# Graph attention on one core: TensorE's work as a loop of eight steps at fixed addresses, features through memory

**Profiler page.** The page is one execution under the profiler, slowest core; times in us unless marked ns, Lnnn a source line. Parts: engine busy times, 40 slices in busy tenths (PEclk is TensorE's granted clock), DMA queues, the critical chain, the costliest instruction groups (busy, mean ns, idle before and its releaser), DMA issues. The chain is left out here.

```text
span 2862.8 us, 116735 instructions
## 1 busy us (share of the span) xinstructions
PE 2599.8 (91%) x49801; PEld 2060.8 (72%) x49801; DVE 2206.0 (77%) x8059; ACT 1564.1 (55%) x1622; POOL 153.6 (5%) x266
## 2 busy tenths in 40 slices
PE   4589999899988988989989989969999999999999
PEld 4589999899988988989988989834444444444444
DVE  5789899899889889989989989977555556555554
ACT  3489888878878878978978989822000000000000
POOL 1100100000000100101100000000000000000000
PEclk9799999999999989999999999989999999999999
DMA  7765545545535535545545410020000000000000
GB/s 110 87 75 45 73 43 57 72 44 55 73 37 58 69 42 58 50 64 59 49 65 59 37 33 18 4 86 1 1 1 0 0 0 1 25 5 30 0 29 15
DMA packets 59505, 116.66 MB, mean 41 GB/s; under 512 B 6816, under 2 KB 16032, under 8 KB 59040
## 3 DMA queue, kind: packets, MB, share of 16 engines
q0 software_dynamic: 36864, 67.13, 27.1%
q1 hardware_dynamic: 22176, 42.54, 4.3%
HBM read 302.45 MB, written 8.52 MB: 109 GB/s over the span
## 5 line engine op out<-in xcount | busy, mean ns | idle before, releaser
L565 ACT ACTIVATE MK<-SN,TB 128x1024 fp8e5<-128x1024 f32 x1328 | 1415.3, 1138 | 259.2 <-PE acc L502 213.6
L502 PE MATMUL acc<-X,MK 128*128 128x66 f16 x32768 | 1416.9, 195 | 80.9 <-issue 69.3
L502 PEld LDWEIGHTS acc<-X,MK 128*128 128x128 fp8e5 x32768 | 1343.6, 98 | 94.9 <-issue 94.0
L502 PE MATMUL acc<-X,AU 128*128 128x99 f16 x8192 | 1018.2, 213 | 46.3 <-DVE MK L633 13.1
L842 PE MATMUL sum<-ED,HS 128*128 128x512 fp8e5 x4096 | 891.5, 380 | 1.0 <-issue 0.5
L985 DVE TENSOR_SCALAR ED<-PK 128x128 uint16 (+1 forms) x4096 | 463.3, 189 | 373.0 <-PE sum L842 372.9
L842 PEld LDWEIGHTS sum<-ED,HS 128*128 128x128 f16 x4096 | 400.7, 98 | 480.8 <-issue 6.3
L618 DVE TENSOR_SCALAR MK<-SN,NT 128x1024 fp8e5<-128x1024 f32 x720 | 521.2, 748 | 88.0 <-DMA SN<-srow 55.1
L502 PEld LDWEIGHTS acc<-X,AU 128*128 128x128 fp8e5 x8192 | 528.5, 99 | 44.5 <-issue 43.7
L631 DVE TENSOR_TENSOR MK<-MK,AU 128x1536 uint16<-128x1536 uint16 x512 | 487.9, 953 | 75.7 <-ACT MK L565 74.6
L122 POOL DMA_DIRECT2D CA<-in_adj x256 | 152.5, 597 | 1473.7 <-PE PKP L137 1443.8
(11 more groups left out here) (115 smaller groups left out, 640.5 us busy)
## 6 DMA issues: line engine op xcount, KB each, us to landing
CA<-in_adj POOLq DMA_DIRECT2D x256, 256.0 KB, 5.2
SN<-srow SPq DMA_DIRECT2D x32, 512.0 KB, 5.5
PK<-in_x SPq DMA_DIRECT2D x8, 512.0 KB, 10.7
XG<-in_x SPq DMA_DIRECT2D x8, 512.0 KB, 4.1
x<-XG SPq DMA_DIRECT2D x8, 512.0 KB, 5.1
H1T<-x SPq DMA_DIRECT2D x8, 512.0 KB, 6.4
XL<-x SPq DMA_DIRECT2D x16, 256.0 KB, 3.1
out<-XL SPq DMA_DIRECT2D x16, 256.0 KB, 3.0
```

The lines of the kernel that those rows point to most:

```text
L502: return pe.matmul(acc[:, bank, col:col + width], lhs, rhs, start=first, stop=last, skip_group_check=True)
L565: c = act.activation(MK[:, n % SLOTS, h, :], SN[:, h, :], ACT.Relu, bias=TB[:, n, h:h + 1], scale=BIG, saturate=False)
```

**Timings so far.**

| what | before |
|---|---|
| median of 3 runs (lowest to highest) | 2858.78 us (2848.18 to 2860.65) |
| the profiled execution's own time, and its span | 2864.6 us, 2862.8 us |
| TensorE matmul busy | 2599.8 us (91%), 49801 matmuls |
| VectorE busy | 2206.0 us (77%) |
| ScalarE busy | 1564.1 us (55%) |
| attention's matmuls, masks and edges (L502) | 32768 and 8192 of them |
| packing matmuls (L137) | 4096 |
| graph matmuls of 128x512 (L842) | 4096, 891.5 us busy |
| queue q1 (all hardware-issued transfers) | 42.54 MB, 4.3% of 16 engines' span |
| queue q8, instructions | 388 packets, 6.36 MB |

**Reference program.**

```python
h = relu(layernorm(x))
h = einsum('ni,hid->hnd', h, W)                     # 4 heads of 32
energy = leaky_relu(s_src[:, :, None] + s_dst[:, None, :], 0.2)
attention = softmax(where(adj > 0, energy, -9e15))
x = x + einsum('hij,hjd->hid', attention, h)        # heads side by side
h = relu(layernorm(x))
for w_self, w_neigh in layers:                      # two graph layers
    h = relu(h @ w_self.T + (adj @ h) @ w_neigh.T)
x = x + h
```

**Modification.**

`X` becomes a tile of the input stage alone, cut in four quarters of 16 blocks instead of by head; each quarter is stored to memory as it is done, and the attention stage loads it back, four blocks at a time, into a ring of eight blocks, once per group. TensorE's program for a group becomes an inner hardware loop of eight passes; a pass is eight steps (640 attention matmuls, in two halves of four steps with the edge matmuls first) and, in groups 0 to 6, 64 packing matmuls in the middle. As the body is the same in every pass, no matmul may start a bank afresh; each group first clears the seven banks with matmuls of zeros. The mask slots go from four to eight, the scores `SN` get a second buffer, and the copies out of the banks move behind the fourth step's masks. ScalarE, VectorE and SyncE have their groups written out instead of looped.

```diff
-EARLY = 1
+MASKS = 8
+EARLY = 3
+TURN = 2 * CHUNK
 # input stage
+            for k in range(HEADS):
+                sp.wait_ge(lo_done, 2 * k + 2)
+                sp.dma_start(xs_dram[4 * k:4 * k + 4].rearrange("m p x -> p m x"),
+                             X[:, 16 * k:16 * k + 16].rearrange("p (m n) i h x -> p m (n i h x)", n=CHUNK)).then_inc(xs_out, 16)
             sp.wait_ge(sr_out, 32)
+            sp.wait_ge(xs_out, 64)
...
-                act.copy(X[:, :, 0, h, c * HC:(c + 1) * HC], FULL[:, j % 2]).then_inc(hi_done, 1)
+                act.copy(X[:, 16 * k:16 * k + 16, 0, :, c * HC:(c + 1) * HC], FULL[:, j % 2]).then_inc(hi_done, 1)
...
 # attention stage
-        MK = sb("MK", [P, SLOTS, HEADS + 1, GW], F8)
-        SN = sb("SN", [P, HEADS, GW], F32)
+        MK = sb("MK", [P, MASKS, HEADS + 1, GW], F8)
+        SN = sb("SN", [P, 2, HEADS, GW], F32)
+        X = sb("XR", [P, TURN, 2, HEADS, 2 * HC], F16)
+        ZERO = sb("ZERO", [P, 512], F16)
...
+            def load_sources(m):
+
+                if m > 1:
+                    sp.wait_ge(masks_free, MASKS + CHUNK * (m - 1))
+                sp.dma_start(X[:, m % 2 * CHUNK:m % 2 * CHUNK + CHUNK].rearrange("p n i h x -> p (n i h x)"),
+                             xs_dram[m % (NB // CHUNK)]).then_inc(x_in[m % 2], 16)
...
-            group(0, {**PACK_AT, **PACK_LATER})
-            with nc.tensor.Fori(1, OCT - 1) as g:
-                group(g, {**PACK_AT, **PACK_FIRST})
-            group(OCT - 1, {})
+            def turn(i, packs):
+                for c in range(2):
+
+                    pe.wait_ge(unpacked, i * (2 * PLANES) + PLANES * (c + 1))
+                    pe.wait_ge(x_in[c], i * 16 + 16)
                     pe.sem_inc(waited, 1)
+                    for s in range(CHUNK * c, CHUNK * c + CHUNK):
+                        for k in range(PLANES):
+                            mm = edges_of(s, k)
+                    mm.then_inc(edges_done, 1)
+                    for s in range(CHUNK * c, CHUNK * c + CHUNK):
+                        pe.wait_ge(masks_ready, i * TURN + (s + 1))
+                        pe.sem_inc(waited, 1)
+                        for k in PLANE_ORDER:
+                            mm = heads_of(s, k)
+                            mm.then_inc(masks_free if k == PLANE_ORDER[-1] else plane_done, 1)
+                    if c == 0 and packs:
+                        for o in range(8):
+                            packing.pack(pe, i + PLANES, o)
+            def clear(g):
+
+                pe.wait_ge(ev_dve, g * 5 + 5)
+                pe.sem_inc(waited, 1)
+                for bank in range(ACC_BANKS):
+                    pe.matmul(acc[:, bank, :], ZERO[:, 0:P], ZERO[:], start=True, stop=False, skip_group_check=True)
+            with nc.tensor.Fori(0, OCT - 1) as g:
+                clear(g)
+                with nc.tensor.Fori(0, NB // TURN) as j:
+                    turn(g * (NB // TURN) + j, True)
+            clear(OCT - 1)
+            with nc.tensor.Fori(NB // TURN * (OCT - 1), NB // TURN * OCT) as i:
+                turn(i, False)
```

More of the change, by code:

```diff
@@ L68 @@
 ACC_BANKS = 7
[L74 to L81, removed]
+TURN = 2 * CHUNK
+KEEP_AT = {TURN * m + TURN - 1: m for m in range(PLANES)}
+PLANE_ORDER = (6, 7, 0, 1, 2, 3, 4, 5)
 EP = 12
@@ L144, in keep, with input_stage @@
         act.copy(self.PK[:, ds(u, 1), :, ds(word, 8)].squeeze(1), self.PKP[:]).then_inc(self.pk_ready, 1)
-def input_stage(nc, mem, packing, x, W, a, ident, srow_dram):
-    X, TB, NT, AB, MEAN, HMAX = mem["X"], mem["TB"], mem["NT"], mem["AB"], mem["MEAN"], mem["HMAX"]
+def input_stage(nc, mem, packing, x, W, a, ident, srow_dram, xs_dram):
+    TB, NT, AB, MEAN, HMAX = mem["TB"], mem["NT"], mem["AB"], mem["MEAN"], mem["HMAX"]
     with ExitStack() as ctx:
@@ L157, in input_stage @@
         XQ = space[:, 0:NB * D].rearrange("p (q d) -> p q d", d=D)
-        FULL = space[:, NB * D:NB * D + 2 * NB * HC].rearrange("p (i q c) -> p i q c", i=2, c=HC)
+        FULL = space[:, NB * D:NB * D + 2 * NB * HC].rearrange("p (i q h c) -> p i q h c", i=2, h=HEADS, c=HC)
+        X = sb("X", [P, NB, 2, HEADS, 2 * HC], F16)
         HF = sb("HF", [P, NB, PC], F32)
@@ L200, in input_stage @@
         lo_done, mean_ps, largest = sem("lo_done"), sem("mean_ps"), sem("largest")
+        xs_out = sem("xs_out")
         x_q = x.rearrange("(u p b) d -> u p b d", u=OCT, b=PLANES)
@@ L302, in _ @@
             for j in range(2 * HEADS):
-                h, c = j // 2, j % 2
+                k, c = j // 2, j % 2
                 act.wait_ge(full, j + 1)
-                act.copy(X[:, :, 0, h, c * HC:(c + 1) * HC], FULL[:, j % 2]).then_inc(hi_done, 1)
+                act.copy(X[:, 16 * k:16 * k + 16, 0, :, c * HC:(c + 1) * HC], FULL[:, j % 2]).then_inc(hi_done, 1)
                 if j in (2, 4, 6):
@@ L408, in _ @@
                 if j < 2 * HEADS:
-                    h, c = j // 2, j % 2
+                    k, c = j // 2, j % 2
                     if j >= 2:
                         dve.wait_ge(lo_done, j - 1)
-                    dve.tensor_tensor(FULL[:, j % 2], HF[:, :, h * HC:(h + 1) * HC],
-                                      EB[:, c, :, h].unsqueeze(2).broadcast_to([P, NB, HC]), ALU.mult) \
+                    dve.tensor_tensor(FULL[:, j % 2],
+                                      HF[:, 16 * k:16 * k + 16, 0:HEADS * HC].rearrange("p q (h c) -> p q h c", c=HC),
+                                      EB[:, c, 16 * k:16 * k + 16, :].unsqueeze(3).broadcast_to([P, 16, HEADS, HC]), ALU.mult) \
                        .then_inc(full, 1)
                 if j >= 1:
-                    h, c = (j - 1) // 2, (j - 1) % 2
+                    k, c = (j - 1) // 2, (j - 1) % 2
                     dve.wait_ge(hi_done, j)
-                    dve.scalar_tensor_tensor(X[:, :, 1, h, c * HC:(c + 1) * HC],
-                                             X[:, :, 0, h, c * HC:(c + 1) * HC],
-                                             -1.0, FULL[:, (j - 1) % 2], ALU.mult, ALU.add).then_inc(lo_done, 1)
+                    dve.tensor_tensor(X[:, 16 * k:16 * k + 16, 1, :, c * HC:(c + 1) * HC], FULL[:, (j - 1) % 2],
+                                      X[:, 16 * k:16 * k + 16, 0, :, c * HC:(c + 1) * HC], ALU.subtract).then_inc(lo_done, 1)
             dve.wait_ge(mean_ps, 1)
@@ L423, in _, with attention_stage @@
                               PT[:, 0, 0:D].rearrange("p (h c) -> p h c", c=HD), 1.0 / N, None, ALU.mult)
-def attention_stage(nc, mem, packing, x, srow_dram, x1_dram):
-    X, TB, NT, AB, MEAN, HMAX, PK = (mem[n] for n in ("X", "TB", "NT", "AB", "MEAN", "HMAX", "PK"))
+def attention_stage(nc, mem, packing, x, srow_dram, xs_dram, x1_dram):
+    TB, NT, AB, MEAN, HMAX, PK = (mem[n] for n in ("TB", "NT", "AB", "MEAN", "HMAX", "PK"))
     with ExitStack() as ctx:
@@ L441, in attention_stage @@
         waited = sem("waited")
-        s_in = [sem(f"s_in{h}") for h in range(HEADS)]
+        s_in = [sem(f"s_in{i}") for i in range(2)]
+        x_in = [sem(f"xr_in{i}") for i in range(2)]
+        zero_set = sem("zero_set")
         unpacked = sem("unpacked")
@@ L447, in attention_stage @@
         masks_free = sem("masks_free")
-        acc_done = sem("acc_done")
+        edges_done = sem("edges_done")
+        plane_done = sem("plane_done")
         ev_dve, ev_act = sem("ev_dve"), sem("ev_act")
@@ L457, in _, with load_s @@
         def _(sp):
[L458 to L468, removed]
+            def load_s(g):
+                if g > 1:
+                    sp.wait_ge(gt_act, (g - 1) * NB)
+                    sp.wait_ge(gt_dve, (g - 1) * NB)
+                sp.dma_start(SN[:, g % 2], srow_dram[:, g * GW:(g + 1) * GW].unsqueeze(0).broadcast_to([P, HEADS, GW])) \
+                  .then_inc(s_in[g % 2], 16)
+            def load_sources(m):
[3 more added lines that the diff above has]
+                             xs_dram[m % (NB // CHUNK)]).then_inc(x_in[m % 2], 16)
             def load_x(u):
+                if u > 0:
+                    sp.wait_ge(x1_out, 16 * u)
                 sp.dma_start(XG[:].rearrange("p h k x -> p h (k x)"), x_u[u]).then_inc(xg_in, 16)
@@ L475, in store_x1 @@
                 sp.dma_start(x1_u[u], XG[:].rearrange("p h k x -> p h (k x)")).then_inc(x1_out, 16)
[L477 to L488, removed]
+            load_s(0)
+            for g in range(OCT):
+                for c in range(NB // CHUNK):
+                    load_sources(g * (NB // CHUNK) + c)
+                    if c == 4 and g + 1 < OCT:
+                        load_s(g + 1)
+                    if c == 11 and g > 0:
+                        store_x1(g - 1)
+                    if c == 13:
+                        load_x(g)
             store_x1(OCT - 1)
@@ L493, in _ @@
         def _(pool):
+            pool.memset(ZERO[:], 0.0).then_inc(zero_set, 1)
             for T in range(PLANES, N // P):
@@ L498, in _, with add_to @@
         def _(pe):
-            def add_to(place, n, lhs, rhs, first, last):
```

(193 more changed lines are left out.)

**After the run.** Run time went down by 2.8%.

The changed kernel takes 2779.4 us (median of 4 runs, 2778.38 to 2780.72) against 2859.72 us for the kernel before on the same chip: a ratio of 0.972, 95% interval 0.968 to 0.976. The prediction was 2797 us, range 2740 to 2880.

The account below looks back on a forecast made before the run. The prediction took TensorE to set attention's pace, held up by late instructions, with VectorE close behind. Gains of 100 us less 12 for clearing, 16 for store and reload and 10 for loop ends gave 62 us: 2797 us, range 2740 to 2880.

Parts of the forecast that it names:

- TensorE's instructions came late: Attention group loop: the 120.6 us of TensorE issue stalls were taken for late instructions, its body being over 10,000 instructions.
- The new pass would be kept: TensorE's attention pass: some 1,410 instructions, expected to be kept like the graph loop's, so the issue stalls go.
- fetched again 64 times: Rival for TensorE's pass: too long to be kept, stalls stay, other costs come on top, about 2900 us; slower 0.22.
- 100 us net would be won: Attention: 100 of 120 us of stalls counted as won, as VectorE has only 26 us of room in 210.
- Clearing the banks: Attention, added work on TensorE: 56 matmuls at 0.22 us, a cost of 12 us.
- The exposed store and the first reload: Last quarter of the store, about 2.2 MB, exposed with its first reload beside the row loads: some 16 us.
- 56 loop ends: TensorE's attention loop: 56 loop ends, at most 0.6 us each in the graph stage, say 10 us.
- VectorE would be the next limit: Attention: VectorE close behind TensorE, busy 184 of 210 us, 26 us of room; longest engine in the last group (185 of 200).
- The sum: Whole kernel: stalls won less clearing, store with reload and loop ends, 100 - 12 - 16 - 10 = 62 us gained.
- the 69 MB of reloads: Attention's loads: the reloads take about 7% of the span on q1, with the queues half idle; no term in the sum.

**Why the prediction was right.**

The main cause is the one forecast: TensorE's instructions came late. In the kernel before, its loop body was a whole group of 64 steps, over 10,000 instructions, which were fetched anew for each group (388 packets of 6.36 MB over the run), and TensorE stood for 120.6 us with nothing to wait for but its next instruction. The changed kernel has a body of eight steps, some 1,410 matmuls and loads, which stays: 35 packets, and 3.8 us of such stalls, all of them in the first pass. With that loop alone written out again, and the rest of the change kept, the kernel took 3011 us, 5.0% more than before instead of 2.8% less. In the changed order of the work the loop is thus worth 224 us, and the rest of the change without it costs about 144 us (5.03% of 2859.72).

Point by point:

- The new pass would be kept, as the graph stage's pass is, and not fetched again 64 times: right. A body of twice the length was not kept: 432 packets and 3145 us. The page "Runtime: NRT & Kernel Launch" of the Trainium skill, under "Instruction fetch mechanics", gives TensorE's instruction memory as 128 KiB or 2,048 instructions, refilled in blocks of 16 KiB. Some 1,410 kept and some 2,800 not kept agree with it. The same section of the Trainium skill calls the cost of crossing from one block to the next "mostly hidden". Here it was not, with 120.6 us of stalls before and 192.9 us in the written-out form.
- Of the 120 us of stalls, 100 us net would be won: TensorE's idle time in attention fell by 100.1 us (156.2 to 56.1), so the net is right, but not its parts. The stalls fell by 117 us and the waits for masks from 24.0 to 0.2 us, while waits for the copies out of the banks at the group ends rose from 9.6 to 49.1 us. That last wait was not in the sum. It is a price of the order chosen and not of the loop: with the copies made three steps earlier it was 9.9 us (and the waits for masks 19.9 us), and the kernel took 2752.65 us.
- Clearing the banks would cost 12 us: it cost 24.8 us. The 0.22 us for a matmul came from graph matmuls at a granted clock of 1.00; seven of the clearing matmuls, behind 7 us of idleness and in a stretch with a mean granted clock of 0.64, took 3.15 us, against 1.67 us where that wait was gone and the clock was 1.00.
- The exposed store and the first reload would cost 16 us: the first edge matmul came 26.7 us later. The first reload took 18.1 us to land, against a median of 3.7 us for all of them; 2 MB of scores and four row loads were in flight beside it. The first mask matmul came only 16 us later, since the kernel before spent 10.1 of its 24.0 us of mask waits there. So part of what the masks gave and part of what the start cost are the same time.
- 56 loop ends at up to 0.6 us would cost 10 us: not seen. All issue stalls of attention together are 3.8 us, and none lies behind the first pass.
- VectorE would be the next limit, with 26 us of room in 210: it did not undo the gain. It is busy for 95% of the attention stage (1521.5 of 1603.7 us) and makes TensorE wait at the group ends. With the copies made earlier half of that wait moved to its masks (0.2 to 19.9 us), and still the kernel was 1.2% faster than the changed one.
- Not foreseen: busy time in attention fell by 10.8 us although clearing was added. The mean granted clock there rose from 0.97 to 0.98.

The sum was 100 - 12 - 16 - 10 = 62 us. Read the same way, the spans give about 101 us from stalls, masks and copies, 11 us from busy time with the clearing in it, 27 us lost at the start and nothing at the loop ends, 84 us in all (80 us between the medians). The cause is right. That the 100 us came out so near is in part luck: 17 us more from the stalls and 24 us from the masks made up for 40 us of waits at the group ends that the sum did not have. The clock and the loop ends then gave back more than the start and the clearing cost beyond the forecast.

The price of the late instructions was underrated in the written-out form: 60 to 110 us were expected for it, and it was 224. In the changed kernel the 64 packing matmuls of a pass stand together, so four row loads that read 1 MB each start together, and behind them the stalls appear: 3.2 us of them in a pass read from its timeline. With the row loads cut to almost nothing, nearly the whole matrix left out, the same number of packets cost 41 us of stalls, and writing the loop out cost 44 us. So some four fifths of the 224 us come from instruction packets that travel beside the row loads. What part of that is due to their coming in a burst, rather than spread over the steps as before, and what the 69 MB of reloads add, was only argued; neither was tried alone. Nor are the 144 us that the rest of the change costs settled term by term; the issue stalls (192.9 against 120.6 us), the later start, the clearing, the copies and the lower clock (0.96 against 0.97 in attention) are the parts that the traces show.

**What to carry to other kernels.**

"Issue" stalls on an engine that sets the pace, together with instruction packets that add up to all its instructions, meant here that its loops were too long to stay; look for a loop in the same trace that runs without packets and cut the body to that size, even if data must be moved to make the addresses repeat. Count what the cut needs besides: here a slow start and a group end, and the latter could be had back by moving the copies. Of the lengths tried, the body a little too long (some 2,800 instructions, 3145 us) was worse than the very long one (3011 us), as it fetched everything and paid at its ends too.

**What was not expected of the hardware.**

How late instruction packets come depends on what else the DMA engines carry: 391 packets cost 192.9 us of TensorE stalls beside bursts of row loads (90% of the 16 engines over the 12 us of one burst) and 41.0 us without them. The late instructions also came with a lower clock: with the loop written out TensorE was busy for 56 us longer with the same matmuls, at a mean granted clock of 0.96 instead of 0.98. And looping back cost nothing that shows while the body stayed (3.8 us of stalls in all, in the first pass), but some 2.6 us each, on average, for a body of twice the length that had to be fetched again.
